# Seven-product 2x2 blocks for most up-projection tiles of two gated layers, with the layers cut into 4, 3, 3, 4 and 4, 3, 4 tiles

**Profiler page.** The page is one execution under the profiler, slowest core; times in us unless marked ns, Lnnn a source line. Parts: engine busy times, 40 slices in busy tenths (PEclk is TensorE's granted clock), DMA queues, the critical chain, the costliest instruction groups (busy, mean ns, idle before and its releaser), DMA issues.

```text
span 776.6 us, 9700 instructions
## 1 busy us (share of the span) xinstructions
PE 732.6 (94%) x3232; PEld 576.8 (74%) x3232; DVE 334.7 (43%) x734; ACT 276.9 (36%) x485; POOL 225.5 (29%) x156
## 2 busy tenths in 40 slices
PE   3899999998999999999999999999999999999991
PEld 1577645776788888888887888888878886787771
DVE  5655533798511111121228511112115883543477
ACT  2324406663222311231235422321224765324333
POOL 2200033663022540251243022540225211422341
PEclk9999999999999999999999999999999999999996
DMA  7698102000021200120210012200020001101002
GB/s 272 258 240 193 55 0 81 1 2 1 28 71 64 82 0 28 56 79 1 81 55 26 28 58 78 81 1 27 27 68 27 1 0 55 54 2 27 1 27 81
DMA packets 15665, 45.03 MB, mean 58 GB/s; under 512 B 2064, under 2 KB 2064, under 8 KB 14608
## 3 DMA queue, kind: packets, MB, share of 16 engines
q1 hardware_dynamic: 14768, 38.32, 14.7%
q0 software_dynamic: 864, 6.29, 3.9%
HBM read 42.51 MB, written 2.10 MB: 57 GB/s over the span
## 4 chain that ended last, share of the span: by engine, by line
PE 77%; DVE 11%; DMA 4%; issue 3%; ACT 3%; POOL 1%; SPq 0%; ACTq 0%; DVEq 0%; POOLq 0%
PE bank L1275 23%; PE bank L1277 23%; PE bank L1276 23%; PE bank L1372 4%; DMA raw<-in_w_in 3%; PE bank L1284 2%; DVE xT_lo L920 1%; DVE stat L882 1%; DMA lat_fc<-in_fc 1%; DVE acc L972 1%; PE bank L1312 1%; DVE y L1066 1%; PE bank L1320 1%; POOL rb L464 1%; POOL st_lo L456 1%
## 5 line engine op out<-in xcount | busy, mean ns | idle before, releaser
L1275 PE MATMUL bank<-xT_hi,up_hi 128*128 128x512 f32 x544 | 214.6, 394 | 6.4 <-DVE xT_lo L920 5.5
L1277 PE MATMUL bank<-xT_hi,up_lo 128*128 128x512 f32 x544 | 213.0, 392 | 0.0
L1276 PE MATMUL bank<-xT_lo,up_hi 128*128 128x512 f32 x544 | 212.8, 391 | 0.0
L366 POOL TENSOR_TENSOR up_lo<-raw,up_hi 128x1024 fp32r<-128x1024 f32 (+1 forms) x35 | 74.8, 2140 | 264.0 <-ACT up_hi L505 263.8
L1116 DVE TENSOR_TENSOR hT<-sg,bank 128x512 f32 (+1 forms) x66 | 45.3, 688 | 228.8 <-PE bank L1277 207.4
L456 POOL TENSOR_TENSOR st_lo<-hT,st_hi 128x512 fp32r<-128x512 f32 (+2 forms) x56 | 83.8, 1502 | 153.2 <-ACT st_hi L698 153.1
L1275 PEld LDWEIGHTS bank<-xT_hi,up_hi 128*128 128x128 f32 x544 | 102.9, 189 | 30.3 <-DVE xT_lo L920 4.9
L1277 PEld LDWEIGHTS bank<-xT_hi,up_lo 128*128 128x128 f32 x544 | 102.8, 189 | 21.8
L1276 PEld LDWEIGHTS bank<-xT_lo,up_hi 128*128 128x128 f32 x544 | 102.9, 189 | 21.2 <-issue 0.2
L679 ACT ACTIVATE sg<-bank 128x512 f32<-128x512 f32 x66 | 39.4, 597 | 192.5 <-PE bank L1277 192.5
L1275 PE MATMUL bank<-wd_hi,st_hi 128*128 128x512 f32 x264 | 103.5, 392 | 0.5 <-POOL st_lo L456 0.4
(11 more groups left out here) (166 smaller groups left out, 837.8 us busy)
## 6 DMA issues: line engine op xcount, KB each, us to landing
raw<-in_up_M SPq DMA_DIRECT2D x14, 512.0 KB, 3.3
wps<-in_wp POOLq DMA_DIRECT2D x6, 1024.0 KB, 11.4
raw<-in_up_F SPq DMA_DIRECT2D x11, 512.0 KB, 3.3
raw<-in_down_M SPq DMA_DIRECT2D x7, 512.0 KB, 3.4
raw<-in_w_in SPq DMA_DIRECT2D x5, 512.0 KB, 7.0
raw<-in_down_F SPq DMA_DIRECT2D x5, 512.0 KB, 3.3
xres<-in_x SPq DMA_DIRECT2D x4, 512.0 KB, 7.6
wps<-in_wp SPq DMA_DIRECT2D x1, 2048.0 KB, 9.9
```

Source lines behind the costliest of these rows:

```text
L366: pool.tensor_tensor(dst, src, hi.bitcast(F32), ALU.subtract).then_inc(S[f"w_lo{slot}"], 1)
L1275: pe.matmul(out, s_hi, m_hi, start=first, stop=False)
L1276: pe.matmul(out, s_hi, m_lo, start=False, stop=False)
L1277: return pe.matmul(out, s_lo, m_hi, start=False, stop=last)
```

**Timings so far.**

- time, median of 3 (lowest to highest): 776.24 us (775.59 to 778.47)
- profiled execution: its own time; its span: 778.54 us; 776.6 us
- TensorE busy: 732.6 us, 94% of the span
- VectorE, ScalarE, GpSimd busy: 334.7, 276.9, 225.5 us
- TensorE share of the chain that ended last: 77%
- mean granted TensorE clock: 0.986

**Reference program.**

```python
# M, hidden 1,792 = 14 tiles of 128
mlp = silu(h2 @ gate_w.T) * (h2 @ up_w.T) @ down_w.T
# F, hidden 1,376, padded to 11 tiles of 128
up = jnp.einsum('td,fd->tf', xf, W_up)
gate = jax.nn.silu(jnp.einsum('td,fd->tf', xf, W_gate))
y = jnp.einsum('tf,df->td', gate * up, W_down)
```

**Patch.** In both gated layers, the tiles from number 4 on are computed as a 2x2 block product with seven products instead of eight: rows are the even and odd token tiles, the contraction is halved, and the columns are gate and up. Each product is 2 contraction steps x 3 passes = 6 matmuls of 512 columns, so a tile takes 42. The first four tiles of each layer stay plain. The products need three sums of weight quarters per tile (four GpSimd additions of 512 elements a partition; the fourth sum is written over the raw weights), each sum split into a high and a low part (1,536 elements on ScalarE and on GpSimd), and four sums of token quarters, made once a layer on VectorE. The recombination is done partly in PSUM, partly by three VectorE additions with three ScalarE copies a tile. M is now cut into 4, 3, 3 and 4 tiles, F into 4, 3 and 4. Down phases of the seven-product blocks have three staging buffers; the first three token tiles are staged without the block's last hidden tile first (early) and with it after (late). The loops over pairs are written out, and `use`, `down_use` and `heir` give each buffer's uses and next tile. The part of the attention weights that was split before is now split in two halves during F's last down phase.

```diff
         self.moe = layer == "E" and final
+        self.gated = layer in "MF"
+        self.opening = self.gated and first == 0
+        self.seven = self.gated and not self.opening
+        self.straight = 0 if self.seven else tiles
+
+
+class Unit:
+
+
...
 def plan():
 
-    blocks = [Block("M", 0, 6, False), Block("M", 6, 4, False), Block("M", 10, 4, True),
-              Block("F", 0, 6, False), Block("F", 6, 5, True),
+    blocks = [Block("M", 0, 4, False), Block("M", 4, 3, False), Block("M", 7, 3, False), Block("M", 10, 4, True),
+              Block("F", 0, 4, False), Block("F", 4, 3, False), Block("F", 7, 4, True),
               Block("A", 0, 0, True, attention=True),
               Block("E", 0, 4, False), Block("E", 4, 4, True)]
-    groups, downs, norms, scales = 0, 0, 2 * NT, 0
...
+        groups += 2 * b.straight
...
+        b.units = []
+        if b.seven:
+            early += 3
+            for tile in range(b.first + b.straight, b.first + b.tiles):
+                u = Unit(len(units), b, tile, tile == b.first + b.tiles - 1)
+                u.bank = (b.first + b.tiles - 1 - tile) % 2
+                u.former = sets[u.bank]
+                sets[u.bank] = u
+                units.append(u)
+                b.units.append(u)
...
+def use(layer, tile):
+
+    slot = tile % 2
+    count = (PIECES + 1 - slot) // 2
+    for other in "MFE":
+        if other == layer:
+            return count + tile // 2
+        count += (TILES[other] + 1 - slot) // 2
+
...
+def heir(layer, tile):
+
+    if tile + 2 < TILES[layer]:
+        return layer, tile + 2
+    if layer == "E":
+        return None
+    other = "F" if layer == "M" else "E"
+    return other, tile % 2 if (tile + 2 - TILES[layer]) % 2 != tile % 2 else tile + 2 - TILES[layer]
+
+
+def sevens(layer, tile):
+
+    return layer in "MF" and tile >= 4
+
+
+def seven_use(layer, tile):
+
+    slot = tile % 2
+    return tile // 2 - 2 if layer == "M" else 5 + tile // 2 - 2
 
...
+            def lo_sums(layer, tile):
+
+                s = tile % 2
+                pool.wait_ge(S[f"ux_hi{s}"], seven_use(layer, tile) + 1)
+                pool.tensor_tensor(ux_lo[s][:, :, :, :].rearrange("p a k n -> p a (k n)"), rx[s][:, :, :],
+                                   ux_hi[s][:, :, :, :].rearrange("p a k n -> p a (k n)").bitcast(F32), ALU.subtract
+                                   ).then_inc(S[f"ux_lo{s}"], 1)
+
+            steps = [0]
+
...
+            def sums(layer, tile):
+
+                s = tile % 2
+                w = raw[s][:, :].rearrange("p (a n) -> p a n", a=4)
+                wait(pool, f"raw_in{s}", 16 * (use(layer, tile) + 1))
+                wait(pool, f"ux_lo{s}", seven_use(layer, tile))
+                step(pool.tensor_tensor(rx[s][:, 0, :], w[:, 2, :], w[:, 3, :], ALU.add))
+                step(pool.tensor_tensor(rx[s][:, 1, :], rx[s][:, 0, :], w[:, 0, :], ALU.subtract))
+                pool.tensor_tensor(w[:, 2, :], w[:, 0, :], w[:, 2, :], ALU.subtract).then_inc(S[f"sums{s}"], 1)
+                pool.tensor_tensor(rx[s][:, 2, :], w[:, 1, :], rx[s][:, 1, :], ALU.subtract
+                                   ).then_inc(S[f"sums{s}"], 1)
 
...
+            def prepare(layer, tile):
+
+                if sevens(layer, tile):
+                    sums(layer, tile)
+
+            def rest_of(layer, tile):
+
+                lo_up(layer, tile)
+                if sevens(layer, tile):
+                    lo_sums(layer, tile)
+
...
+
+            for b in blocks:
+                for u in b.units:
+                    first = u.at == b.straight
+                    freed, own = heir(b.layer, u.tile - 1), heir(b.layer, u.tile)
+                    if not first:
+                        lo_up(*freed)
+                    if u.last:
+                        for v in range(3):
+                            stage_lo(b, v, v, "early")
+                    if not first and sevens(*freed):
+                        lo_sums(*freed)
+                    if not first and not u.last:
+                        prepare(*own)
+                for p in range(b.straight // 2):
+                    if p == 1 and b.opening:
+                        prepare(b.layer, 4)
+                        prepare(b.layer, 5)
+                    if p == 1:
+                        for u in range(2):
+                            stage_lo(b, u, u)
+                    for s in range(2):
+                        following = heir(b.layer, b.first + 2 * p + s)
+                        if following is not None and not sevens(*following):
+                            rest_of(*following)
                 if b.attention:
                     for u in range(2):
                         stage_lo(b, u, u)
-                with pool.Fori(0, NT // 2 - 1) as p:
+                if b.seven:
+                    for u in range(3):
+                        stage_lo(b, u, u, "late")
+                    last = b.units[-1]
+                    for tile in range(3, NT):
+                        stage_lo(b, tile, tile % 3)
+                        if b.layer == "F" and b.final and tile in (4, 6):
+                            mix_rest(tile // 2 - 2)
+                        if b.final and tile == 5:
+                            rest_of(*heir(b.layer, last.tile))
+                    if not b.final:
+                        prepare(*heir(b.layer, last.tile))
+                        rest_of(*heir(b.layer, last.tile))
+                        prepare(*heir(b.layer, last.tile + 1))
...
+                        rest_of(b.layer, 4)
+                        rest_of(b.layer, 5)
+                        prepare(b.layer, 6)
 
...
+            def stage_h(b, tile, u, part=None):
+
+                wait(act, "down_mm", b.down0 + tile - (2 if b.seven else 1))
+                first, stop, name = 0, b.tiles, "st_hi_done"
+                if part is not None:
+                    made = b.units[-1].index + (part == "late")
+                    wait(act, "odd_done" if tile % 2 else "even_done", made)
+                if part == "early":
+                    stop, name = b.tiles - 1, "early_hi"
+                elif part == "late":
+                    first = b.tiles - 1
                 k = KD if b.moe else 0
-                act.activation(st_hi[u][:, k:k + b.tiles, :], hT[:, 0:b.tiles, tok(tile)], ACT.Copy
-                               ).then_inc(S["st_hi_done"], 1)
+                dst = se_hi if b.layer == "E" else st_hi
+                act.activation(dst[u][:, k + first:k + stop, :], hT[:, first:stop, tok(tile)], ACT.Copy
+                               ).then_inc(S[name], 1)
 
...
+            def sum_hi(b, i):
+
+                wait(act, f"xs_sum{i}", 1 + (b.layer == "F"))
+                if i == 4:
+                    copy(halves(xT_hi, 0, 1), halves(part4, 0, 1), "xs_hi_done4")
+                else:
+                    copy(xs_hi[i - 1][:, :, :], part[i - 1][:, :, :], f"xs_hi_done{i}")
...
+            def unit(b, u):
+
+                first = u.at == b.straight
+                b0, b1, b2 = BANKS[u.bank]
+                freed = heir(b.layer, u.tile - 1)
+                act.wait_ge(S["m1_mm"], u.index + 1)
+                copy(gate_even[u.bank][:, :], bank[b0][:, :], "top_done")
+                if u.last and u.at % 2 == 0:
+                    hi_down(b, u.at // 2)
+                if not first:
+                    wait(act, "m4_mm", u.index)
+                    hi_up(*freed)
+                act.wait_ge(S["m5_mm"], u.index + 1)
+                if u.former is not None:
+                    act.wait_ge(S["odd_done"], u.former.index + 1)
+                copy(up_odd[u.bank][:, :], bank[b2][:, :], "fifth_done")
+                if not first:
+                    hi_sums(*freed)
+                if u.last:
+                    for v in range(3):
+                        stage_h(b, v, v, "early")
+                act.wait_ge(S["m6_mm"], u.index + 1)
+                copy(gate_odd[u.bank][:, :], bank[b0][:, :], "second_done")
+                act.wait_ge(S["c11_done"], u.index + 1)
+                act.activation(gate_even[u.bank][:, :], gate_even[u.bank][:, :], ACT.Silu).then_inc(S["g11_done"], 1)
+                if u.at % 2 == 0 and not u.last:
+                    hi_down(b, u.at // 2)
+                act.wait_ge(S["c12_done"], u.index + 1)
+                act.activation(gate_odd[u.bank][:, :], gate_odd[u.bank][:, :], ACT.Silu).then_inc(S["g12_done"], 1)
+                if u.last:
+                    for v in range(3):
+                        stage_h(b, v, v, "late")
...
+            def x_sums(b):
+
+                one, two, other = quarters(part[0][:, :, :]), quarters(part[1][:, :, :]), quarters(rest[0][:, :, :])
+                dve.wait_ge(S["xT_lo_done"], b.norm0)
+                dve.tensor_tensor(one, f32(halves(xT_hi, 0, 1)), f32(halves(xT_hi, 0, 0)), ALU.subtract)
+                link(dve.tensor_tensor(other, f32(halves(xT_lo, 0, 1)), f32(halves(xT_lo, 0, 0)), ALU.subtract))
```

(149 more changed lines are left out.)

505 lines of the change are left out of this document (311 added, 194 removed).

**Estimate beforehand.** TensorE was taken to set the time in up and down phases, at about 0.225 us a matmul. From 776 us, 23 saved and 9 of added waits gave 762 us, range 755 to 771 us.

**After the run.** New time over old: 0.9972, so close to no change.

The changed kernel takes 775.91 us (median of 20 runs, 772.95 to 777.51), the kernel before, on the same chips, 777.86 us (median of 20, 775.59 to 781.61): a ratio of 0.9972, 95% interval 0.9960 to 0.9984. The forecast was 762 us in a range of 755 to 771 us. The 102 matmuls did disappear, and the time fell by only 2 us.

The account below looks back on a forecast made before the run.

Parts of the forecast that it names:

- The saving: Up phases: 6 of 48 matmuls leave each of 17 tiles, 102 x 0.225 = 23 us, all on the path.
- the sum of what is given back: Waits at seven-product tiles and late staging: 3 + 4.5 + 4 = 11.5 us at most, counted as 9.
- the late staging: Each of five blocks: this staging takes longer than the matmuls that hide it, about 0.8 us, 4 in the sum.
- GpSimd's work: Per seven-product tile 11 us against TensorE's 9.5: too slow inside an up phase, keeping up only on average.
- 3 us for the first seven-product tile of each layer: At that tile, waits for the low parts of the weight sums, about 1.5 us each, 3 in the sum.
- 4.5 us for ScalarE in the three-tile blocks: ScalarE waits for a weight sum, then copies and stages before evacuating the sixth product, about 1.5 us per block.

**Why the prediction was wrong.**

**The saving was right.** It was said that 102 matmuls at 0.225 us leave the path, 23 us. The trace after has 102 fewer, at 0.2267 us, and the up phases with seven products have not one gap: 120 matmuls in 27.2 us. The 48-to-42 arithmetic is worth 23.1 us on this kernel.

**The step that failed is the sum of what is given back: 9 us, all at seven-product tiles and at the late staging (the copy of a block's last hidden tile for its first three token tiles).** Measured in the traces, 22.1 of the 23.1 us come back, all in down phases, and the kernel takes 775.9 us instead of 762. The main cause, with 7.2 of the 22.1 us, was not in the sum at all: the change also moves the low part of the attention weights from VectorE's up phase to two GpSimd subtractions of 2.4 us in F's last down phase, where VectorE runs the layer norm's chain of small dependent steps. These steps were blocked until GpSimd's operations ended, 1.2 to 2.3 us instead of 0.16, and TensorE waited for the normalized tiles, up to 2.7 us at a time. The phase took 36.1 us where 24.5 would have kept the pace of before. Its granted clock was 0.91, against 1.00 without the subtractions, which is 3.4 of the 7.2 us. With the two subtractions cut to 16 elements the phase took 28.9 us and the kernel 769.3 us (ratio to the kernel before 0.9890, against 0.9972 for the change); with them on VectorE, all work kept, 30.6 us and 770.0 us (0.9903); put into the kernel before alone, they cost 4.2 us (ratio 1.0051, interval 1.0031 to 1.0071). The prediction did not speak of that move; it only counted GpSimd's work by its sum. An idle engine is not a free one when its operation holds up another.

The Trainium skill, page "SBUF — State Buffer", section "Who interferes with whom", says that a VectorE instruction with two SBUF inputs contends with a GpSimd instruction that reads SBUF, and that whoever comes first has the shared ports for the whole instruction while the other blocks fully. The trace agrees: steps with two SBUF inputs ended within 0.03 us of GpSimd's end, and an addition with one input in PSUM kept its 0.67 us. The first blocked step, `ry<-ve`, has one SBUF input and a constant, and it took 2.32 us instead of 0.17 as well.

**Second, the fourth token sum.** The prediction did not price VectorE's work on the token sums. Three operations of 1,024 elements after the first token tile of each opening down phase, and GpSimd's staging, block each other; the phases took 24.3 and 24.5 us. With that sum cut to 64 elements they took 21.9 and 22.0 us: 4.9 us. With both causes out the kernel took 764.2 us (ratio 0.9814), and with the late staging off the path too, 761.1 us. That 764.2 is close to the 762 of the forecast is luck: some 10 us still come back in it, in the down phases of three tiles (3.9), of M's last block (1.3) and of F's last (4.4), where 9 were counted for reasons of which most did not occur.

**Third, the waits that were in the sum.** The late staging was put at 0.8 us in each of five blocks, 4 us. Taking it off the path shortened the down phase of each of the three three-tile blocks by 0.7 us and those of the two four-tile blocks not at all (27.2 us, and 28.9 against 28.8): it cost 2.1 us, about half of the term. The three-tile blocks gave back 1.3 us each; of the other 0.6 us, 0.3 us is TensorE's wait for VectorE's addition to `xres`. M's last block gave back 1.3 us, and its wait for a normalized tile was 1.5 us instead of 0.7 before. The other two terms, 3 us for the first seven-product tile of each layer and 4.5 us for ScalarE in the three-tile blocks, did not come at all, as the up phases are without gaps. Behind them stood a misreading of GpSimd's and ScalarE's work: the sums of weight quarters were taken as 512 elements a partition and their high and low parts as 1,536. (The description of the change ahead of the prediction has the same wrong sizes.) They are 256 and 768, as the trace of the changed kernel has it (GpSimd, by shape; count, busy, mean ns):

```profile
L483 POOL TENSOR_TENSOR ux_lo<-rx,ux_hi 128x768 fp32r<-128x768 f32 x17 | 31.4, 1849 | 0.0
...
L503 POOL TENSOR_TENSOR rx<-raw,rx 128x256 f32<-128x256 f32 x17 | 18.9, 1110 | 0.0
L500 POOL TENSOR_TENSOR rx<-raw 128x256 f32<-128x256 f32 x17 | 16.6, 975 | 0.0
```

With 0.94 us for each of the other two sums and 2.46 us for the low part of the raw weights, GpSimd needs 8.3 us for a tile, not 11, and TensorE takes 9.5: GpSimd keeps up inside an up phase too. So the 9 us were wrong twice, with 7.5 us of waits that are not there and without the two causes that are.

**Still open.** Of the 11.6 us in F's last down phase, 4.4 us stay without the two subtractions, among them two waits of 1.5 us for normalized tiles; the late staging is not among them. That the phase is shorter by a tile and the norm chain as long as before is argued, not shown: no run tried a fifth tile there, and M's last block, with four tiles before and after, has a longer wait for a normalized tile too (1.5 us instead of 0.7).

**What to carry to other kernels.**

Work that is moved to an idle GpSimd is to be laid against what VectorE does at that moment: a 2.4 us subtraction beside a chain of 0.16 us steps costs up to 2.2 us on the chain. Look for small operations whose duration in the trace is many times that of their like, and compare their ends with GpSimd's; the list of TensorE's waits named only the copy that follows them. When a change cuts work in one phase and refills others, compare phases against their own floor (matmuls times the pace), as here, where all the loss lay in down phases, and the saved matmuls in up phases.

**What the hardware showed that I had not expected.**

Steps on two numbers a partition took up to 2.32 us beside GpSimd, and back-to-back GpSimd operations caught four steps in a row: 5.4 us in the chain of one pair of token tiles. The order of arrival decides it: where VectorE's operation of 1,024 elements had started first (243.52 us), it kept its 1.22 us and GpSimd's staging took 2.13 instead of 1.3. And the same code of this phase lost four steps in one trace and, with the fourth token sum cut elsewhere, one in another.

The idle time seems to have had a price of its own. After TensorE had waited 2.7 us for a normalized tile, and again after 2.3 us, the granted clock fell from 1.00 (2.4 GHz) to half (1.2 GHz) for a few microseconds; from 591.5 to 594.8 us, matmuls start 0.43 us apart instead of 0.227. Windows of the changed kernel, each with such a stretch in it:

```profile
590.00:595.00 5.00, 4.95 (x19) 3.85 (x20) 4.37 (x15) 4.24 (x7) 1.49 (x2) 0.66 0.01 2
600.00:605.00 5.00, 4.31 (x16) 3.39 (x17) 4.58 (x17) 3.52 (x6) 0.00 (x0) 0.67 0.00 0
```

Over the 37.4 us of the phase the mean is 0.91, which is 3.4 us of full-speed time. With the subtractions left out the longest wait was 1.5 us, the clock 1.00, and this loss was gone, with 3.5 us of TensorE's waits in the phase (6.5 became 3.0): by these numbers nearly half of the 7.2 us that the subtractions cost in this phase was the clock's. With the fourth token sum cut, one wait of 2.7 us was followed by one such fall; with the move made in the kernel before, a wait of 2.1 us was not. No run changed the clock alone, so that the waits brought the falls is not shown.
